# Moving one projection item to the next step and copying the heads earlier in a fused attention and mixture-of-experts kernel

## The diff under test

The last item of the second half, `(1, 4)`, is taken in step 3 instead of step 2, by TensorE and by ScalarE, in the looped passes and the last. In step 2 of the looped passes ScalarE copies the heads ahead of `rows_joined` of the second expert tile and of the first tile's Relu, instead of behind them. In the other steps the copy stays where it was.

```diff
-ITEMS = {0: [(1, 0), (1, 1)], 1: [(1, 2), (1, 3)], 2: [(1, 4)],
+ITEMS = {0: [(1, 0), (1, 1)], 1: [(1, 2), (1, 3)], 3: [(1, 4)],
          5: [(2, 0)], 6: [(2, 1)], 8: [(2, 2)], 9: [(2, 3)], 10: [(2, 4)]}
...
+            def heads_hi(g, u):
+
+                act.wait_ge(o_mm, unit(g, u + 1))
+                nc.scalar.copy(oT[0][:, :, :].rearrange("p h (c q) -> p c h q", c=4),
+                               p_o[:, :].rearrange("p (c h q) -> p c h q", c=4, h=HG)).then_inc(o_hi, 1)
+
             def a_step(g, s, joining):
...
+                if s == 2:
+                    heads_hi(g, 0)
                 if tile_at(JOIN_STEP, s, last) is not None:
                     rows_joined(g, JOIN_STEP[s], last)
                 if s > 1 and tile_at(X_STEP, s, last) is not None:
                     rows_hi(g, X_STEP[s])
...
                     nc.scalar.activation(y[:, :], p_y[:, :], ACT.Relu, scale=0.5).then_inc(y_relu, 1)
-                if 2 <= s <= T + 1:
-                    act.wait_ge(o_mm, unit(g, s - 1))
-                    nc.scalar.copy(oT[0][:, :, :].rearrange("p h (c q) -> p c h q", c=4),
-                                   p_o[:, :].rearrange("p (c h q) -> p c h q", c=4, h=HG)).then_inc(o_hi, 1)
+                if s != 2 and 2 <= s <= T + 1:
+                    heads_hi(g, s - 2)
```

## The computation

```python
def reference(x, wq, wk, wv, wo, W_gate, b_gate, W_e, b_e):   # x: 2 x 512 x 512
    xn = layernorm(x)
    # attention: 32 query heads, 8 key/value heads, head size 128, causal, window of 64
    q, k, v = xn @ wq.T, xn @ wk.T, xn @ wv.T
    s = einsum('bhgnd,bhmd->bhgnm', q, k) / sqrt(128)
    p = softmax(where(mask, s, -inf))
    attn = einsum('bhgnm,bhmd->bhgnd', p, v) @ wo.T
    # experts: 8 of them, the best 2 by x @ W_gate + b_gate for each token
    y_all = relu(einsum('bsd,edh->bseh', xn, W_e) + b_e)
    ffn = take(y_all, top2).mean()
    return x + attn + ffn
```

## Where the time went without the edit

| | |
|---|---|
| median of 3 runs | 673.92 us (673.74 to 675.23) |
| the profiled execution, its own time | 674.05 us |
| its span | 671.2 us |
| TensorE matmul busy | 642.5 us, 96% |
| VectorE / ScalarE / GpSimd busy | 378.3 (56%) / 382.4 (57%) / 299.6 (45%) us |
| TensorE's share of the chain that ended last | 85% |
| granted TensorE clock, mean | 0.997 |
| ScalarE's eviction of a query item, L651 | 583 ns each |

### Its profile

One profiled execution on the slowest core, in us unless ns is written; L12 is line 12 of the kernel. 1 busy time (PEld: TensorE's weight loads), 2 busy tenths in 40 slices (PEclk: granted clock), 3 DMA queues, 4 the chain that ended last, 5 costly groups with the idle time before them and its releaser, 6 DMA issues.

```text
span 671.2 us, 9831 instructions
## 1 busy us (share of the span) xinstructions
PE 642.5 (96%) x3164; PEld 539.5 (80%) x3164; DVE 378.3 (56%) x774; ACT 382.4 (57%) x638; POOL 299.6 (45%) x279
## 2 busy tenths in 40 slices
PE   8999989999899998999899998999899998999997
PEld 8888877888688887888688886888688886888886
DVE  6523167734776277734776277734776277732454
ACT  4662377645774467645774467645774467645752
POOL 3262167423763067423763067423763067423525
PEclk9999998999999999999999999999999999999999
DMA  8554759635975469525975469525975469624435
GB/s 298 201 218 168 212 141 239 120 59 178 226 170 113 141 159 240 114 55 180 214 180 116 139 160 240 115 54 180 210 184 112 132 170 239 118 53 165 109 76 191
DMA packets 129858, 107.22 MB, mean 160 GB/s; under 512 B 88240, under 2 KB 103600, under 8 KB 129840
## 3 DMA queue, kind: packets, MB, share of 16 engines
q1 hardware_dynamic: 124064, 92.58, 50.9%
q0 software_dynamic: 5776, 14.42, 10.9%
HBM read 69.23 MB, written 17.04 MB: 129 GB/s over the span
## 4 chain that ended last, share of the span: by engine, by line
PE 85%; ACT 6%; DVE 5%; issue 3%; POOL 1%; DMA 0%; ACTq 0%; DVEq 0%
PE p_item L1187 32%; PE p_out L1325 15%; PE p_y L1187 9%; PE p_out L1331 7%; PE p_o L1342 6%; PE p_item L1232 6%; PE p_scores L1371 5%; ACT w_e_hi L641 2%; DVE p_planes L1103 1%; ACT planes L740 1%; PE p_scores L1407 1%; DVE p_pt L1097 1%; DVE rsum L1093 1%; ACT pT L756 1%; POOL w_e_lo L507 1%
## 5 line engine op out<-in xcount | busy, mean ns | idle before, releaser
L507 POOL TENSOR_TENSOR w_e_lo<-stage,w_e_hi 128x1024 fp32r<-128x1024 f32 x46 | 113.2, 2564 | 161.8 <-ACT w_e_hi L641 161.7
L1325 PE MATMUL p_out<-w_o_hi,oT_hi 128*128 128x512 f32 x252 | 100.1, 397 | 11.5 <-ACT oT_hi L802 11.5
L1187 PE MATMUL p_item<-xT_hi,w_q_hi 128*128 128x512 f32 x256 | 106.7, 417 | 0.0
L1187 PE MATMUL p_item<-xT_hi,w_q_lo 128*128 128x512 f32 x256 | 100.4, 392 | 0.0
L1187 PE MATMUL p_item<-xT_lo,w_q_hi 128*128 128x512 f32 x256 | 99.7, 390 | 0.0
L1325 PE MATMUL p_out<-w_o_lo,oT_hi 128*128 128x512 f32 x252 | 98.9, 392 | 0.0
L1043 DVE TENSOR_TENSOR acc<-p_out,acc 128x512 f32<-128x512 f32 x63 | 43.1, 685 | 95.3 <-PE p_out L1331 95.3
L513 POOL TENSOR_TENSOR carry<-iota_e 128x1 f32<-128x1 f32 x69 | 17.5, 254 | 123.8 <-ACT y L799 83.2
L1342 PE MATMUL p_o<-pT,v 128*128 128x256 f32 x256 | 66.2, 380 | 1.8 <-ACT pT L758 1.8
L1331 PE MATMUL p_out<-w_o_hi,oT_lo 128*128 128x512 f32 x252 | 67.6, 390 | 0.0
L1060 DVE TENSOR_TENSOR oT_lo<-p_o,oT_hi 128x512 fp32r<-128x512 f32 x64 | 44.1, 689 | 38.7 <-ACT oT_hi L802 33.3
(11 more groups left out here) (193 smaller groups left out, 1312.5 us busy)
## 6 DMA issues: line engine op xcount, KB each, us to landing
stage<-in_we SPq DMA_DIRECT2D x46, 512.0 KB, 4.9
stage<-in_wq SPq DMA_DIRECT2D x16, 512.0 KB, 5.6
stage<-in_wo SPq DMA_DIRECT2D x16, 512.0 KB, 7.5
be_b<-in_be SPq DMA_DIRECT2D x23, 256.0 KB, 3.3
v_rows<-qT SPq DMA_DIRECT2D x16, 256.0 KB, 2.1
v<-v_rows SPq DMA_DIRECT2D x16, 256.0 KB, 3.5
y_rows<-y POOLq DMA_DIRECT2D x3, 768.0 KB, 6.2
acc<-in_x SPq DMA_DIRECT2D x8, 256.0 KB, 8.3
```

Source lines behind the costliest of these rows:

```text
L507: nc.gpsimd.tensor_tensor(lo_ap, staged(name), F(hi_ap), ALU.subtract).then_inc(w_split, 1)
L1187: ins = nc.tensor.matmul(out_ap, a, b, start=(n == 1), stop=(n == 3 * len(terms)))
L1325: nc.tensor.matmul(output_bank(u, last)[:, :], oT[0][:, h, :], w_o[n][:, h, :], start=(h + n == 0), stop=False)
```

## Measured

New time over old: 0.9915, so faster.

| | before | after |
|---|---|---|
| median | 673.92 us (7 runs, 673.21 to 675.23) | 668.12 us (7 runs, 666.25 to 670.25) |
| span of the profiled execution | 671.2 us | 666.2 us |
| TensorE matmul busy | 642.5 us | 643.4 us |
| granted TensorE clock, mean | 0.997 | 0.994 |

The ratio of after to before is 0.9915, 95% interval 0.9898 to 0.9932: 5.8 us are gained. The runs of after are spread over 4.0 us, those of before over 2.0 us.

What follows compares the result with a forecast made beforehand. TensorE was taken to bound the kernel, with two stops in each looped pass, together 20.7 us. A net 1.2 us a pass, 8.4 us over seven, and near zero in the last gave 665.5 us, range 662 to 669.5.

Steps and rivals of the forecast that it cites:

- The stop at the output product: Step 3 of each looped pass: TensorE's wait for the copied heads goes away, though not all of it is gained.
- waits for the probabilities: Step 3 of each looped pass: TensorE will wait here instead, about 0.9 us.
- the wait at the expert product: Second expert tile's product: TensorE's wait for the low half of its rows stays as before, 1.5 us.
- 1.2 us a pass: Net gain in each of seven looped passes, as planes, probabilities and exponentials of step 3 come 1.2 to 1.3 us earlier.
- an earlier Relu: Step 2, ScalarE: the Relu, bounded by the bias at 250.23, runs at about 250.35 instead of 251.19.
- the slot of the heads copy behind it: Step 2, ScalarE: the heads copy behind the Relu, 0.46 us from start to start, is gone.
- The last pass: The pass after the looped ones loses a filler in step 2 and gains one in step 3: near zero.
- The way in which it would be slower: Heads copy stalls ScalarE in step 2; step 3's eviction delays rows 0.58 us in seven passes: about 678 us; slower 0.04.

## Afterwards

### Why the prediction was right, and where it was off by 2.6 us

The forecast was 665.5 us, faster by 8.4, with a range of 662 to 669.5; 668.12 us was measured, faster by 5.8.

**Main cause.** Before the change TensorE made the heads product of step 2 behind a projection item, so ScalarE evicted the item, then joined the planes and ran the Relu, and copied the heads only behind these. With the item in step 3 the eviction no longer stands ahead of planes and Relu; the heads product starts 2.7 us earlier, counted from VectorE's bias in the same pass, and ScalarE copies the heads while it would be idle. Its chain from the start of the bias over Relu, expert weights and probabilities to the exponentials of step 3 is shorter: 5.96 us before, 4.73 to 5.20 after in passes 2 to 7. The second expert tile's product, for which TensorE waits in every looped pass, comes 3.6 us behind these exponentials in both kernels. With the item moved alone the kernel took 669.29 us, 4.7 of the 5.8 us; with the copy moved alone, behind the late product, it took 685.71 us.

**The stop at the output product.** That it goes away, and that only a part of it is gained because the next waits hang on ScalarE, was right. The wait of 11.5 us is gone, and 7.5 us of waits for the probabilities stand in its place (0.69 to 1.15 us in passes 2 to 7, forecast 0.9); the wait at the expert product stayed at 1.4 us a pass (forecast 1.5).

**1.2 us a pass.** The forecast added up an earlier Relu and the slot of the heads copy behind it, and took the sum in all seven looped passes. It is right in its terms, a little too large in the first of them. The forecast let the Relu start right behind the bias and did not ask when the planes land, the 16-bit halves of the rows that a DMA transposes and ScalarE joins ahead of the Relu. They came 6.0 to 6.5 us after their issue, ScalarE waited 1.0 to 1.5 us for them in passes 2 to 7, and the Relu ran 0.91 to 1.39 us behind the bias's start instead of about 0.8. Before, the item's eviction had hidden most of that landing, and no wait showed. The gain was 0.77, 0.99, 1.20, 1.19 and 1.24 us from the expert product of one pass to that of the next, for passes 3 to 7 (1.08 on average), with waits for the planes of 1.46, 1.25, 1.04, 1.02 and 0.99 us. In the first pass the forecast's 1.2 us were never to be had: there the Relu ran 0.73 us behind the bias already before the change, and the expert product came 0.5 us earlier, the copy's slot alone. With the planes sent for ahead of a 512 KB load, ScalarE did not wait for them, the gain was 1.42 us a pass, and the kernel took 665.96 us. The Trainium skill, page "DMA: Bandwidth & Descriptors", section "Queues, rings and completion order", says that on each DMA engine descriptors are consumed in ring order, and that completion is not in order all the same. The trace agrees with the first in so far as the planes, issued at 242.75 us ahead of the load, were in use at 248.20 (5.45 us later), and issued at 243.28 behind it they came at 249.75 (6.47 us later).

**The term that was missing.** The forecast had no change of clock in it. In the first pass TensorE stopped for 2.20 us at the heads product, and the granted clock was at the lower of its two levels (1.2 instead of 2.4 GHz) for 6.8 us, of which 4.2 us lay behind the expert product, TensorE's next wait. The interval from the first pass's expert product to the second's took 76.38 us, 0.8 longer than before the change. With matmuls in the stop, whose result is not used, the clock stayed at 1.00, that interval took 74.20 us and the kernel 666.39 us, 1.7 less. The kernel before has a stop of 2.92 us in its first pass and 3.4 us at half clock as well, but they lie wholly ahead of the wait at the expert product, and from output to expert product it took 6.72 us with them and 6.73 without: they cost nothing, so the change had nothing to win back there. In the profiled run 5.0 us of the forecast 8.4 came: 0.7 us are missing in the first pass, 2.0 in the interval with the lower clock, 0.6 in the five others for the planes. The clock is the larger part. The Trainium skill, page "TensorE: Matmul & The Clock Gate", section "What's actually happening", says that "the default state is throttled, and activity releases the throttle"; the trace agrees: the clock fell after the stop of 2.20 us and was back at 1.00 in the window from 112 us, with TensorE busy throughout from 108.

**The last pass.** Forecast near zero; from its start to the last addition it gained 0.5 us (106.54 us from the second tile's product at 561.48 to the addition at 668.02 before, 106.03 after). The last output took 0.6 us longer to end, so the span shows nothing of it.

**The way in which it would be slower.** It was named as the heads copy stalling ScalarE in step 2, at 678 us. The copy waited 0.35 us for its product, in time in which ScalarE had nothing else ready. With the item back in step 2 a stall of that kind was there: 0.37 us a pass by ScalarE's chain, less than the 0.58 us priced, but 1.4 to 2.2 us more in each pass in which the clock fell, which the forecast had not priced at all, and 685.71 us in the end.

**What stays open.** How much the early copy adds to the moved item: 0.46 us of ScalarE's order in the lines, about 0.2 us a pass between the traces, not resolved by the times (668.12 against 669.29 us, with overlapping intervals). The comparison is blurred by the clock, which stayed at 1.000 in two of four runs with the item alone and in one of seven with the whole change. And what made the planes land later in the third and fourth pass of the profiled run (waits of 1.46 and 1.25 us) than in the others.

### What to carry to other kernels

When one product waits for a copy on another engine, look at what runs ahead of the producer as well as ahead of the copy: to move an unrelated product behind the producer gave 4.7 us here, and to move the copy forward without it cost 11.7 us, most of it by the clock. Before an engine is sent to work earlier, look up when the DMAs that it reads have landed; a wait that a neighbouring copy had hidden becomes the new limit. And price a stop of TensorE by what the clock does behind it, and by how much of the stretch at the lower clock lies behind TensorE's next wait: here what lay ahead of that wait cost nothing, and 4.2 us behind it cost 2.2.

### What was not expected of the hardware

A stop of 2.2 us can be enough for the lower clock, and need not be: with the copy alone TensorE stopped for 2.19 us in all seven looped passes; in five of them the clock went to 0.50 for 6.8 us, in two (338.30 and 570.39 us) it stayed at 1.00. With the item alone a stop of 2.16 us in the first pass left it at 1.00 in the profiled run, while stops of 2.20 us lowered it in the profiled runs of the change and of the kernel with the planes sent for first. The longer stop of the kernel before (2.92 us) went with the shorter stretch at half clock (3.4 us against 6.8). That one cost nothing, since it ended ahead of a wait that other engines set; the stretches of 6.8 us made a pass of about 76 us 1.4 to 2.2 us longer. The length of a stop did not tell its price. What decides whether a stop of 2.2 us lowers the clock is not shown by these runs.
